# A four-layer graph network on one core: phases without barriers between them, one joint square root per step, and dot products shared by three engines

### What does this kernel compute?

```python
u  = segment_sum(x[src], dst);   x = LN(x + LN(relu(u @ W.T) + x) * gamma + beta)  # layer 0
z  = x @ W1;  e = leaky_relu((z @ a[:d])[src] + (z @ a[d:])[dst])
x  = LN(x + segment_sum(softmax_by_dst(e)[:, None] * z[src], dst))                     # layer 1
hn = LN(x) * gamma2 + beta2
x  = LN(x + hn @ Ws + segment_mean(hn[src], dst) @ Wn + b)                             # layer 2
m  = segment_sum(x[src] @ Wm.T + bm + embed[type], dst)
x  = LN(x + GRU(m, x))                                                                 # layer 3
```

### What does the change do?

Four things are done. (1) Most `finish` waits between phases go; the first steps of the next phase wait for the single things that they need, and the first four loads of a phase are issued in the phase before. (2) In AB the three row norms of one loop turn (of blocks g, g-3 and g-6) share one square root and one reciprocal of 128x40 values, and the arguments of the roots are formed on VectorE. (3) The order of stages within AB changes. (4) Of the 25 groups of dot products, VectorE takes 11, in extra turns of C1's loop; POOL multiplies the other 14 after its gather, and ScalarE and VectorE sum seven each.

```diff
 def unrolled(steps, stages):
-    lag = max(o for o, _ in stages)
+    stages = [(o, body, (more + [0])[0]) for o, body, *more in stages]
+    lag = max(o + more for o, _, more in stages)
     for i in range(steps + lag):
-        for o, body in stages:
-            if 0 <= i - o < steps:
+        for o, body, more in stages:
+            if 0 <= i - o < steps + more:
                 body(i - o, (i - o) % R)
...
+    MID, LATE = 3, 6
+    OWN = 11
...
+        AHEAD = {"L0": "AB", "C1": "L0", "C2": "L1", "L2": "C2", "C3": "L2", "L3": "C3"}
...
-            finish(pool, "AB")
             q = ph["L0"]
             for g in range(q.steps):
...
+                else:
+                    pool.wait_ge(*qa.done("xn", last_in(qa, r)))
+                    hold()
+                    pool.wait_ge(*qa.done("y", last_in(qa, r)))
+                    hold()
...
             straight("G1", homei, tab12)
+            q = ph["DP"]
+            for k in range(q.steps):
+                if q.old(k, 2):
+                    pool.wait_ge(*(ph["DV"].done("rv", k // 2 - 1) if k % 2 else ph["DA"].done("ra", k // 2 - 1)))
+                    hold()
+                g_.tensor_tensor(ring(DP_, k % 2), tiles(S, OWN + k, W)[:, :, 0:D],
+                                 wa_b[:, 0, :].unsqueeze(1).to_broadcast([P, W, D]), ALU.mult).then_inc(st["pp"], 1)
...
+            def arguments(i, k):                      # VectorE
+                for g, name in ((i, "ag1"), (i - MID, "ag2"), (i - LATE, "ag3")):
+                    if 0 <= g < ND:
+                        dve.wait_ge(*q.done(name, g))
+                v.tensor_scalar(arg[:, k, 0:3, :], mvj[:, k, :, :, 1], EPS, None, ALU.add).then_inc(st["arg"], 1)
+                dve.wait_ge(*qj.done("arg", i, 1))
+                hold()
+                v.scalar_tensor_tensor(arg[:, k, 3, :], arg[:, k, 1, :], EPS, mvj[:, k, 1, :, 1], ALU.mult, ALU.add)\
+                    .then_inc(st["arg"], 1)
+                dve.wait_ge(*qj.done("arg", i, 2))
+                hold()
+                v.scalar_tensor_tensor(arg[:, k, 4, :], arg[:, k, 3, :], EPS, mvj[:, k, 1, :, 1], ALU.mult, ALU.add)\
+                    .then_inc(st["arg"], 1)
+            def inverse(i, k):
+                dve.wait_ge(*qj.done("sqj", i))
+                v.reciprocal(rsj[:, k], sdj[:, k]).then_inc(st["rcj"], 1)
...
+            def shifts(i, k):
+                dve.wait_ge(*qj.done("rcj", i))
+                v.scalar_tensor_tensor(nmj[:, k, 0:3:2, :], mvj[:, k, 0:3:2, :, 0], -1.0, rsj[:, k, 0:3:2, :], ALU.mult, ALU.mult)\
+                    .then_inc(st["nmj"], 1)
...
             unrolled(q.steps, [
+                (1, inverse, LATE),
                 (6, bn_stage(q, "bn3", st3, O3, lambda g, r: q.done("x3", g))),
+                (1, shift, LATE),
+                (1, shifts, LATE),
+                (0, bn_stage(q, "bn1", st1, lambda r: ring(X_, r), lambda g, r: q.moved("ldx", g, r))),
                 (3, bn_stage(q, "bn2", st2, lambda r: wide(2 * (r % 2)), lambda g, r: q.done("y", g))),
+                (6, joint_ag("ag3", "bn3", st3, 2, LATE)),
+                (0, joint_ag("ag1", "bn1", st1, 0, 0)),
+                (3, joint_ag("ag2", "bn2", st2, 1, MID)),
+                (5, factors),
+                (0, arguments, LATE),
+                (5, third)])
-            finish(dve, "AB")
...
+            def own_dots(g, r):
+                pair = [k for k in (2 * g, 2 * g + 1) if k < OWN]
+                for k in pair:
...
+                    v.tensor_tensor(half(k), tiles(S, k, W)[:, :, 0:D], wa_b[:, 0, :].unsqueeze(1).to_broadcast([P, W, D]),
+                                    ALU.mult).then_inc(st["pd"], 1)
+                for k in pair:
+                    dve.wait_ge(*qo.done("pd", k))
+                    hold()
+                    v.tensor_reduce(tiles(sS, k, W), half(k), AX, ALU.add).then_inc(st["rd"], 1)
+            def pool_dots(g, r):
+                dve.wait_ge(*qp.done("pp", 2 * g + 1))
+                v.tensor_reduce(tiles(sS, OWN + 2 * g + 1, W), ring(DP_, 1), AX, ALU.add).then_inc(st["rv"], 1)
+            n1 = ph["C1"].steps
+            gated("C1", [(n1, own_dots, (OWN + 1) // 2 - n1), (n1 + 1, pool_dots, qv.steps - n1)])
+            finish(dve, "C1")
             finish(dve, "G1")
...
+            def roots(i, k):                          # ScalarE
+                act.wait_ge(*qj.done("arg", i))
+                s.activation(sdj[:, k], arg[:, k], ACT.Sqrt, bias=zeroc[:, 0:1]).then_inc(st["sqj"], 1)
...
             unrolled(q.steps, [
-                (5, copy(q, "ev", "tr", lambda r: ring(A2_, r % 2), wide(4), "yw", 2)),
                 (4, hn),
                 (1, xn),
-                (8, x3),
-                (3, roots),
-                (6, root(q, "sq3", "ag3", sd2, var(mv3))),
-                (0, root(q, "sq1", "ag1", sd1, var(mv1)))])
-            finish(act, "AB")
-            act.wait_ge(*V.at("one0"))
+                (0, roots, LATE),
+                (7, x3),
+                (4, copy(q, "ev", "tr", lambda r: ring(A2_, r % 2), wide(4), "yw", 2))])
             layer0()
...
+            def pool_dots(g, r):
+                act.wait_ge(*ph["DP"].done("pp", 2 * g))
+                for j in range(W):
+                    t = (OWN + 2 * g) * W + j
+                    ins = s.activation(ring(DP_, 0)[:, j, :], ring(DP_, 0)[:, j, :], ACT.Copy, accum_out=sS[:, t:t + 1])
+                ins.then_inc(st["ra"], 1)
+            gated("C1", [(ph["C1"].steps + 1, pool_dots, ph["DA"].steps - ph["C1"].steps)])
```

More of the change, by code:

```diff
@@ L233, in finish, with last_in @@
                 eng.wait_ge(rg[k[0]][k[1]] if isinstance(k, tuple) else st[k], n)
-        def begins_after(eng, *names):
-            for n in names:
-                finish(eng, n)
+        AHEAD = {"L0": "AB", "C1": "L0", "C2": "L1", "L2": "C2", "C3": "L2", "L3": "C3"}
+        def last_in(q, r):
+            return max(g for g in range(q.steps) if g % R == r)
         X_, O_, A_ = 0, 32, 65
         A2_, A3_, M_ = 81, 97, 113
+        DP_ = 96
         OW = flat(BUF[:, 32:65, :])[:, 0:R * W * DF].rearrange("p (r t d) -> p r t d", r=R, t=W)
@@ L356, in dense, with load_x @@
                 unrolled(ph[name].steps, [(0, load), (lag, store)])
-            def load_x(q, g, r, source, freed, first=X_):
+            def load_x(q, g, r, source, freed, first=X_, prior=None, was=()):
                 if q.old(g):
@@ L362, in load_x @@
                         sp.wait_ge(*q.done(k, g - R))
+                        hold()
+                elif prior is not None:
+                    for k in was:
+                        sp.wait_ge(*prior.done(k, last_in(prior, r)))
                         hold()
@@ L373, in store_nodes, with seq_part, spread @@
                 sp.dma_start(dest, ap).then_inc(rg[key][r], 16)
+            def seq_part(t, g, n):
+                if isinstance(g, int):
+                    return t[g * n * D:(g + 1) * n * D]
+                return t[DS(g * (n * D), n * D)]
+            def spread(t, g, n):
+                return seq_part(t, g, n).rearrange("(o f) -> o f", o=1).to_broadcast([P, n * D])
             sp.wait_ge(*V.at("wcx"))
@@ L392, in store3, with slot_phase @@
                 store_nodes(q, g, r, nodes(tab3, g), A3_, "st2")
[L393 to L406, removed]
+            unrolled(q.steps, [(0, load), (7, store12), (9, store3)])
+            qa = ph["AB"]
+            for r in range(R):
+                if r < 2:
+                    sp.wait_ge(*qa.moved("st2", last_in(qa, r + 2), r + 2))
+                    hold()
+                else:
+                    sp.wait_ge(*qa.done("y", last_in(qa, r)))
+                    hold()
+                sp.dma_start(flat(ring(M_, r)), spread(same_d, r, W)).then_inc(rg["ldm"][r], 16)
+            def slot_phase(name, table, freed_x, keep, lag, dest, take=None, rows=lambda r: OW[:, r], early=False, ahead=()):
                 q = ph[name]
                 def load(g, r):
-                    if table is not None:
-                        load_x(q, g, r, tiles(slots(table), g, W)[:, :, 0:D], freed_x)
                     if take is not None:
@@ L416, in load @@
                         sp.dma_start(flat(ring(A_, r % 2)), spread(take, g, W)).then_inc(rg["lda"][r], 16)
+                    if table is not None and take is None:
+                        load_x(q, g, r, tiles(slots(table), g, W)[:, :, 0:D], freed_x, prior=ph["C2"], was=("y",))
                     if q.old(g):
@@ L419, in load @@
                         hold()
+                    elif early:
+                        sp.wait_ge(*ph["C2"].done("w", ph["C2"].steps - 1))
+                        hold()
                     sp.dma_start(flat(ring(M_, r)), spread(keep, g, W)).then_inc(rg["ldm"][r], 16)
+                    if take is not None:
+                        load_x(q, g, r, tiles(slots(table), g, W)[:, :, 0:D], freed_x)
                 def store(g, r):
@@ L425, in store, with later, last_layer @@
```

(142 more changed lines are left out.)

102 lines of the change are left out of this document (44 added, 58 removed).

### Where does the old version spend its time?

The page is one execution under the profiler, slowest core; times in us unless marked ns, Lnnn a source line. Parts: engine busy times, 40 slices in busy tenths (PEclk is TensorE's granted clock), DMA queues, the critical chain, the costliest instruction groups (busy, mean ns, idle before and its releaser), DMA issues. The chain is left out here.

```text
span 3503.8 us, 50706 instructions
## 1 busy us (share of the span) xinstructions
PE 2586.6 (74%) x10375; PEld 1496.5 (43%) x10375; DVE 2971.6 (85%) x13052; ACT 2572.7 (73%) x6495; POOL 1859.3 (53%) x1714
## 2 busy tenths in 40 slices
PE   0778888888887677768860466885777788599995
PEld 0345444444444444434430454443666444344442
DVE  4799999999999789959989796998999599677775
ACT  0799999999999857768880244887999588645453
POOL 0877777777777477747740003775000577324444
PEclk7898898988889888889985677998788899799998
DMA  1455554444434334435540894565444355423331
GB/s 44 138 175 170 179 149 140 137 143 140 143 137 146 140 112 145 133 99 169 173 137 16 253 289 155 170 174 145 137 147 143 118 168 175 129 76 103 103 102 54
DMA packets 230395, 490.89 MB, mean 140 GB/s; under 512 B 54642, under 2 KB 113138, under 8 KB 230086
## 3 DMA queue, kind: packets, MB, share of 16 engines
q1 hardware_dynamic: 178886, 410.12, 34.9%
q0 software_dynamic: 51200, 77.54, 9.9%
HBM read 277.95 MB, written 211.32 MB: 140 GB/s over the span
## 5 line engine op out<-in xcount | busy, mean ns | idle before, releaser
L538 POOL DMA_INDIRECT S<-t,homei x600 | 637.9, 1063 | 888.2 <-issue 880.9
L1173 PE MATMUL PS<-BUF,whT 128*128 128x512 f32 x1476 | 694.0, 602 | 3.6 <-ACT BUF L1461 3.6
L735 DVE BATCH_NORM_STATS2 st<-BUF 128x6 f32<-128x128 f32 x2952 | 603.5, 277 | 8.0 <-DMA BUF<-in_x_dram 4.1
L1188 PE MATMUL PS<-ident,BUF 128*128 128x128 f32 x2952 | 425.9, 290 | 235.3 <-DMA BUF<-t 75.4
L1188 PEld LDWEIGHTS PS<-ident,BUF 128*128 128x128 f32 x2952 | 356.7, 150 | 396.6 <-issue 268.3
L1173 PE MATMUL PS<-BUF,ident 128*128 128x512 f32 x984 | 522.4, 656 | 0.0
L1469 ACT ACTIVATE BUF<-BUF,nm,rs 128x128 f32<-128x128 f32 x1184 | 476.5, 527 | 21.4 <-DVE nm L757 21.4
L1173 PE MATMUL PS<-bias,ones 3*128 3x512 bf16 x492 | 210.2, 427 | 369.6 <-DVE BUF L865 189.3
L1575 ACT ACTIVATE BUF<-BUF,nm,rs 128x128 f32<-128x128 f32 x984 | 392.1, 479 | 40.6 <-DVE nm L911 40.1
L1173 PE MATMUL PS<-wsc,BUF 128*128 128x128 f32 x1968 | 398.2, 346 | 0.0
L744 DVE BATCH_NORM_AGGREGATE mv<-st 128x2 f32<-128x6 f32 x4536 | 357.6, 151 | 22.2 <-issue 0.2
(11 more groups left out here) (217 smaller groups left out, 4618.6 us busy)
## 6 DMA issues: line engine op xcount, KB each, us to landing
t<-BUF SPq DMA_DIRECT2D x147, 520.0 KB
BUF<-t SPq DMA_DIRECT2D x147, 512.0 KB
t<-BUF SPq DMA_DIRECT2D x122, 512.0 KB, 2.9
BUF<-in_x_dram SPq DMA_DIRECT2D x97, 512.0 KB
out_dram<-BUF SPq DMA_DIRECT2D x97, 512.0 KB
BUF<-keep_d SPq DMA_DIRECT2D x50, 512.0 KB, 5.7
BUF<-same_d SPq DMA_DIRECT2D x25, 512.0 KB, 5.8
BUF<-take_d SPq DMA_DIRECT2D x25, 512.0 KB, 5.7
```

Source lines behind the costliest of these rows:

```text
L538: g_.indirect_dma_start(out=S[:, t, 0:width], out_offset=None, in_=table[:, :], in_offset=bass.IndirectOffsetOnAxis(ap=index[:, t:t + 1], ...
L735: ins = v.bn_stats(stats[:, j, :], src_[:, j, :])
L1173: return te.matmul(o, a, b, start=start, stop=stop)
L1188: ins = te.transpose(o[:, j, :], source[:, j, :], ident[:, :])
```

### What were the times without the change?

| | before |
|---|---|
| time, median of 3 | 3509.79 us (3506.35 to 3512.66) |
| time of the profiled execution | 3505.65 us |
| its span | 3503.8 us |
| granted clock of TensorE, mean | 0.867 |
| TensorE busy | 2586.6 us (74%) |
| VectorE busy | 2971.6 us (85%) |
| ScalarE busy | 2572.7 us (73%) |
| POOL busy | 1859.3 us (53%) |

### What was predicted before the run?

VectorE was expected to bound the joint pass at 10.7 us a step, and the gather to set the path to the dot products. Savings of 50 + 58 + 85 = 193 us gave 3317 us, range 3230 to 3410.

### Faster or slower?

The edit saved 3.9% of the run time.

The changed kernel takes 3370.38 us (median of 4, 3369.56 to 3370.82), against 3508.07 us for the kernel before in the same comparison: a ratio of 0.9606, 95% interval 0.959 to 0.9623, or about 138 us less. The prediction was 3317 us, range 3230 to 3410. The profiled execution took 3369.56 us, its span is 3367.8 us, and the spans of the two profiles differ by 136.0 us.

What follows compares the result with a forecast made beforehand.

Steps and rivals of the forecast that it cites:

- The joint pass: Layer-0/1 pass of 98 steps, about 11.2 us each: VectorE would bound the step at 10.7 us, saving 50 us.
- the added argument operations: Joint pass: three dependent operations added on VectorE to form the roots' arguments, counted against its merged reciprocals and shifts.
- The stall that the prediction could not explain: Joint pass: one old VectorE shift averages 821 ns instead of 0.17 us, for a reason the rows did not show.
- may stall too: Joint pass: the merged VectorE shift might stall like the old one; no separate size was given.
- The dot products: Behind the gather: 14 POOL products take 33 us, other engines' work beside them; finished near 1845 instead of 1903 us, saving 58.
- C1 starting sooner: Dense piece beside the gather: its earlier start was counted as no gain, since the gather would hide it.
- The waits between phases: Phase boundaries: without barriers TensorE's 15 us waits shrink; five boundaries at about 17 us each with drains save 85 us.
- The strongest way to the other side: Joint pass: VectorE's argument chain delays ScalarE's root over 2 us a step, costing 200 us, ending near 3520; slower: chance 0.03.

### Why the time fell by 138 us and not by 193

The direction and the range of the prediction held, and the sum was 53 us too optimistic. The measured 138 us have three causes of known size: with waits between phases and old dot products put back, so that only the joint square root was left, the kernel was 59 us faster than before; putting the waits alone back into the changed kernel cost 58 us; putting the old dot products alone back cost about 20 us.

*The joint pass was given 50 us and brought 59 us; its size held, its reason did not.* The prediction let VectorE bound the step, at 10.7 us, and feared the added argument operations there. The step went from 11.13 to 10.51 us, and ScalarE with its one wait sets it: over 700 us of the pass it was busy for 671.15 us and waited 28.8 us for the statistics behind VectorE's stalled shift before the change, and was busy for 667.98 us and waited 31.8 us for VectorE's shift after it. With POOL's multiply by gamma cut to an eighth of its rows, ScalarE was busy for 700.00 of 700 us in the kernel before and for 699.81 in the changed one, while VectorE was busy for only 620.83 and 661.40. In that form the step is 10.62 us with five small roots and 9.99 us with one joint root, and five small roots hold ScalarE for 0.95 us where the joint one holds it for 0.22 us: the saving is the roots that ScalarE no longer issues. The order of the stages was changed with them and was not tested by itself. The three argument operations cost VectorE 0.17 to 0.18 us each, and they did not set the pace.

*The stall that the prediction could not explain is POOL's multiply.* In about every second step of the changed kernel one VectorE shift of 8 values, about 0.16 us by itself, lasts until POOL's multiply by gamma ends: 715.91 + 1.67 = 717.58 us, where the multiply ran to 717.54 us. So it was with each of the 35 stalled shifts of 66. ScalarE then waits, 0.93 us in this step. The shift reads two tensors in SBUF, as does a VectorE dot product that took 3.20 us instead of 1.22 beside a product of POOL. The statistics of 8 x 128 values (1.58 us), and a sum with one operand in PSUM (1.21 us), ran beside POOL at their usual length. The Trainium skill, "SBUF — State Buffer", section "SBUF: two separate sides", calls the port pair that VectorE and GpSimd share an exclusive lock, taken for a whole instruction by a GpSimd operation or by a VectorE operation with two SBUF inputs or in a two-port mode; the trace agrees, at 1.67 us for a 0.16 us shift. Two operations of 16 values with one input stalled behind the gather too (1.25 and 2.03 us); in which mode they ran no run shows. With the short multiply the stall was gone (154 ns mean instead of 893), and the changed kernel fell by 57 us, the kernel before by 60 us. The prediction said that the merged shift "may stall too". It did not: the three shifts became two, the merged one of 16 values takes 0.165 us, and the single one ahead of it meets the multiply. But the stall did stay, and kept its price, 0.5 us a step.

*The dot products were given 58 us and brought 20 us: this is the step that failed.* The prediction took the path behind the gather, POOL's 200 fetches of source rows, to be 14 products of POOL at full rate, 33 us, with VectorE's and ScalarE's part beside them. The products did take 34.2 us, but spread over 63.4 us. POOL has two buffers; each is freed by an engine that works through its queue in order, and that queue also holds the last steps of the dense piece C1 and, on VectorE, 11 groups of its own. POOL waited 28.7 us for VectorE. When ScalarE was made to sum all 14 groups, POOL waited 28.4 us for ScalarE, and the time was not measurably different.

VectorE's queue gives the measured length, as an estimate from these traces. With the old dot products put back, VectorE was through with C1 only 292 us after the gather's first fetch, 22 us later than the gather itself. To this the new form adds about 35 us of dot work on VectorE (11 products and 18 sums of 1.2 us each), about 10 us by which its operations lasted longer beside POOL's products, and 7 us of waiting for POOL's last products: about 344 us. That 344.0 us were measured is luck in the last digits, as the terms are rounded and 2 us of closing steps are left out. The old form waited 10.4 us for C1's last store and then ran its 60 us of VectorE work with no gap, 363.8 us in all. The prediction also counted nothing for C1 starting sooner, since the gather would hide it; C1 ended after the gather, and its earlier start brought about 6 us.

*The waits between phases were given 85 us, five boundaries at 17 us, and brought 58 us.* Cut at VectorE instructions that both traces have, the boundary into L0 gave 1.5 us and the shorter L0 behind it 11.4 us; the other four gave 7.3, 10.0, 10.6 and 10.1 us, and C1's earlier start 6 us at the dot products. L0's fetches now start at 1125.8 us, before the joint pass has ended at 1146.8, and VectorE's waits in front of L0's relus fell from 28.4 to 13.9 us; that the one is the reason for the other was not tested. The step that was mis-sized is to take the idle time in front of a phase's first instruction, 15 us on TensorE, plus a drain, as what a barrier costs. Part of that time is a chain that the phase needs anyway. Ahead of C3, VectorE's wait for the first gate fell from 20.12 to 10.24 us; what stays is the way of the first block through transposes, eviction, gates and ScalarE. Into L0 another order took the barrier's place: the masks go into memory that the last blocks' rows still occupy, and the first scan waits 11.45 us for them.

*The strongest way to the other side*, arguments on VectorE that delay ScalarE's root by over 2 us in each step, did not happen: over 66 steps ScalarE waited 0.1 us in all in front of the joint root.

### What carries over to other kernels?

When two engines look equally full, ask which one has gaps that a named instruction of the other fills: an instruction that waits within itself counts as busy, and 48 of VectorE's 673 busy us in the changed kernel's 700 were such a wait. When work is shared out into a drain, that is, into the last steps of a phase, price it by the queues that free its buffers, in their order, and not by the producer's rate. The idle time in front of a phase is not the price of its barrier: subtract the first block's own way through the engines, and look for buffers of the phase before that the first loads reuse.

### What did the runs show of the hardware?

A VectorE shift of 8 values per partition, 0.16 us by itself, took up to 2.92 us when it met a POOL multiply of 2.36 us over 1024 values, and each of the 35 that stalled in 700 us ended within 0.04 us of the end of a multiply; with the multiply cut short two kernels were 57 and 60 us faster. With ScalarE busy without a gap, five square roots of 128x8 values held it for 0.95 us, 0.19 us each, and one of 128x40 values for 0.22 us: at this size the cost went with the number of instructions, not of values.
